# Feed-forward of a two-attention block: maxima in halves, gate biases and turned weights in other banks, first chunk's queries ahead of the second chunk's gates

## The chip, the core and the metric

One core of a Trainium2 chip runs the whole block. Its engines work side by side, each through its own list of instructions in order, and wait for each other by semaphores: TensorE (PE; PEld is its weight load), VectorE (DVE), ScalarE (ACT), GpSimd (POOL), and the queue that starts transfers (SP). The metric is the device time of one execution in microseconds (us), the median over runs. Times of day in this text are us from the start of the profiled span.

## What is computed

Four residual steps on x of 16 sequences of 256 tokens, 128 wide: attention A (16 heads of 64, causal), the feed-forward, attention B (16 heads of 8), and the feed-forward again with the same weights. The change is in the feed-forward alone, which therefore runs twice:

```python
h = gelu(concat([x, slot_mean]) @ w1 + b1)
route_logits = (h @ w2 + b2) / (abs(tau) + 0.1)          # 64 slots for each token
topk_vals, topk_idx = top_k(route_logits, 8)
alpha = scatter of softmax(topk_vals)                    # tokens x 64, 8 not zero
si = einsum('bts,btd->bsd', alpha, x) / alpha.sum(axis=1)
i_r, i_z, i_n = split(si @ Wih.T + bih); h_r, h_z, h_n = split(S @ Whh.T + bhh)
r = sigmoid(i_r + h_r); z = sigmoid(i_z + h_z); n = tanh(i_n + r * h_n)
S_new = (1 - z) * n + z * S
q, k, v = S_new @ wq + bq, S_new @ wk + bk, S_new @ wv + bv
y = S_new + softmax(q @ k.T * scale) @ v                 # over the 64 slots
slot_values = layernorm(y) @ wvp + bvp
x = x + einsum('bts,bsd->btd', alpha, slot_values) @ wo + bo
```

## The kernel before

x lies in SBUF as X, 32 tiles of 128 tokens. The feed-forward splits the 16 sequences into two chunks (c = 0 and 1) of 8 sequences, 16 tiles each. Each chunk goes through the same steps, and the list `F_PLAN` is the one order of all steps of both chunks. Each engine walks `F_PLAN` through its own function (`f_tensor`, `f_scalar`, `f_vector`, `f_gpsimd`) and issues what it has to do for the step; a step for which an engine has no branch is passed over there. So the list sets the order on every engine, and semaphores do the rest. `rep` is 0 in the first feed-forward (some 510 to 589 us) and 1 in the second (800 us to the end). Attention B begins only when the first feed-forward's result is in X, and nothing follows the second but the store of the output.

The steps, with the tiles they write: `hidden` turns the normalized x, multiplies by w1 and applies Gelu (f_xt, f_h). `logits` makes 16 groups of 64 logits, one for each tile, 8 in each of two banks; the order `f_order` puts the first 8 in the first bank. `topa` takes the 8 largest of each group (MAX8, f_v) and subtracts the maximum (f_e); `topb` marks the 8 largest (MATCH_REPLACE, f_z). `expo` is the exponential on ScalarE, `alpha` makes the routing weights (f_al). `read` multiplies the weights with x on TensorE and then turns them (eight transposes, for `out` at the end); ScalarE copies the turned weights to f_alt. `slots` divides by the sum (f_si), `inputs` turns that (f_sit), `wih` puts the gate biases gate_h into two banks by an identity matmul and then multiplies with Wih. `gates` and `candidate` are the tanh steps and `new` makes the new slots (f_sn). `qkv`, `scores`, `probs`, `attend`, `values`, `out` and `add` are the slots' attention, its normalization and the sum back into X.

Each chunk has four PSUM banks B (0 to 3 for chunk 0, 4 to 7 for chunk 1), and two banks L for its logits that belong to the other chunk's B: 6 and 7 for chunk 0, 4 and 5 for chunk 1. In the kernel before, the gate biases and the turned weights go into the same two banks, B[2] and B[3]. So the biases wait until ScalarE has copied the turned weights out:

```python
elif kind == "wih":
    pe.wait_ge(f["alt_ev"], k)
    for n in range(2):
        pe.matmul(B[2 + n][:, :].rearrange("p (b s) -> p b s", s=NS), ident[:, :],
                  gate_h[:, n:n + 1, :].to_broadcast([128, CB, NS]), start=True, stop=False)
```

f_z, f_v and f_sum are one buffer each for both chunks; f_e, f_al, f_alt and all later tiles are one for each chunk.

Of the kernel before, what the change touches and what calls it, by code (L numbers as in the profile page):

```python
# [38 lines left out]
CT = CB * QT  # L39
# [126 lines left out]
def fills_of(steps):  # L166
# [19 lines left out]
          ("topa", 0), ("topb", 0), ("topa", 1), ("expo", 0), ("expo", 1), ("alpha", 0), ("read", 0), ("topb", 1), ("slots", 0),  # L186
          ("inputs", 0), ("wih", 0), ("alpha", 1), ("gates", 0), ("candidate", 0), ("read", 1), ("new", 0), ("slots", 1),
          ("qkv", 0), ("inputs", 1), ("scores", 0), ("wih", 1), ("gates", 1), ("probs", 0), ("candidate", 1), ("attend", 0),
          ("new", 1), ("qkv", 1), ("values", 0), ("scores", 1), ("out", 0), ("probs", 1), ("attend", 1), ("add", 0),
          ("values", 1), ("out", 1), ("add", 1)]  # L190
# [54 lines left out]
def build(nc, x_in, w_in, shapes, scratch, out):  # L245
    ctx = ExitStack()
    with ctx:
# [711 lines left out]

        def f_banks(c):  # L960

            return PS[4 * c:4 * c + 4], (PS[6:8], PS[4:6])[c]
# [30 lines left out]
        def f_tensor(pe, rep):  # L993
            def do(kind, c, k):
# [8 lines left out]
                elif kind == "logits":  # L1003
                    for t in range(CT):
                        if t % 4 == 0:
                            pe.wait_ge(f["gelu"], (k - 1) * GROUPS + t // 4 + 1)
                        o = f_order(t)
                        ins = pe.matmul(L[o // 8][:, (o % 8) * NS:(o % 8 + 1) * NS], f_h[:, t * 128:(t + 1) * 128],
                                        w2s[:, :], start=True, stop=True)
                    ins.then_inc(f["logit_mm"], 1)  # L1010
                elif kind == "read":
# [7 lines left out]
                    ins.then_inc(f["si_mm"], 1)  # L1019
                    for n in range(CT // 2):  # L1020
                        ins = pe.transpose(B[2 + n // 4][:, (n % 4) * 128:(n % 4 + 1) * 128],
                                           v["al"][:, 2 * n:2 * n + 2, :].rearrange("p a s -> p (a s)"), ident[:, :])
# [6 lines left out]
                elif kind == "wih":  # L1029
                    pe.wait_ge(f["alt_ev"], k)  # L1030
                    for n in range(2):
                        pe.matmul(B[2 + n][:, :].rearrange("p (b s) -> p b s", s=NS), ident[:, :],
                                  gate_h[:, n:n + 1, :].to_broadcast([128, CB, NS]), start=True, stop=False)
                    pe.wait_ge(f["sit"], k)
# [3 lines left out]
                elif kind == "qkv":  # L1038
                    pe.wait_ge(f["gates_tanh"], 2 * k)
                    pe.matmul(B[2][:, :].rearrange("p (a d) -> p a d", a=PAIRS), ones[0:1, :],  # L1040
# [21 lines left out]
                elif kind == "attend":  # L1062
# [6 lines left out]
                    ins.then_inc(f["y_mm"], 1)  # L1069
                    pe.matmul(B[2][:, :], ident[:, :], v["sn"][:, :], start=True, stop=False, skip_group_check=True)  # L1070
# [5 lines left out]
                elif kind == "values":  # L1076
# [18 lines left out]
        def hidden_scalar(act, c, k):  # L1095
            for n in range(GROUPS + 1):
# [4 lines left out]
                if n == 0 and c:  # L1101
                    act.wait_ge(f["logit_mm"], k - 1)
# [5 lines left out]
        def f_scalar(act, rep):  # L1108
            def do(kind, c, k):
# [9 lines left out]
                elif kind == "read":  # L1119
                    act.wait_ge(f["alt_mm"], k)  # L1120
                    for n in range(2):
                        ins = act.activation(v["alt"][:, 4 * n:4 * n + 4, :].rearrange("p a s -> p (a s)"), B[2 + n][:, :],
                                             ACT.Copy)
# [11 lines left out]
                elif kind == "qkv":  # L1135
                    act.wait_ge(f["qk_mm"], k)
                    act.activation(v["q"][:, :], B[0][0:DQ, :], ACT.Identity, bias=w["bqk"][0:DQ, :]).then_inc(f["q"], 1)
                    act.wait_ge(f["v_mm"], k)
# [7 lines left out]
                elif kind == "attend":  # L1146
# [4 lines left out]
        def f_vector(dve, rep, chain):  # L1151
# [8 lines left out]
            def do(kind, c, k):  # L1160
# [6 lines left out]
                if kind == "topa":  # L1167
                    dve.wait_ge(f["logit_mm"], k)
                    for t in range(CT):
                        ins = dve.max(f_v8[:, t, :], L[t // 8][:, (t % 8) * NS:(t % 8 + 1) * NS])  # L1170
                    link(ins)
# [6 lines left out]
                elif kind == "topb":  # L1178
                    for t in range(CT):
                        ins = dve.match_replace(f_z[:, t, :], f_v8[:, t, :], L[t // 8][:, (t % 8) * NS:(t % 8 + 1) * NS],  # L1180
                                                TAKEN)
                    link(ins)
# [36 lines left out]
                elif kind == "qkv":  # L1219
# [275 lines left out]
```

## Time and profile before

| what | us |
|---|---|
| median of 3 runs | 886.03 (884.98 to 886.19) |
| the profiled execution | 888.32 |
| its span on the core | 886.2 |
| TensorE busy in the span | 779.7 (88%) |
| VectorE busy in the span | 652.8 (74%) |
| ScalarE busy in the span | 482.5 (54%) |
| GpSimd busy in the span | 418.3 (47%) |

The profiled execution is one of its own, 2.3 us longer than the median; all times of day come from it. TensorE is busy almost throughout attention A (0 to some 510 us) and waits most in the two feed-forwards, where each chunk's steps follow one another. A share of the whole span says little about these two stretches of some 60 us.

### The profile page before, as it was taken

What the parts mean: (1) busy time and instruction counts of PE and PEld (TensorE: products, weight loads), DVE (VectorE), ACT (ScalarE), POOL (GpSimd) and SP (SyncE); (2) the same over time, 40 slices, a digit from 0 to 9 for tenths busy, and PEclk for the clock granted to TensorE, in tenths of its full rate; (3) what the DMA queues carried; (4) which work ended last, traced back from release to release, by engine and by line L of the source; (5) the groups of instructions that cost most, each with busy time, mean ns of one, the idle gap of its engine ahead of it and who ended that gap; (6) DMA issues with size and microseconds to landing.
All of it is one profiled execution on the core that took longest, in us unless ns stands there. A gap on an engine that the chain in (4) does not pass through costs nothing.

```text
span 886.2 us, 25741 instructions
## 1 busy us (share of the span) xinstructions
PE 779.7 (88%) x10372; PEld 599.7 (68%) x10372; DVE 652.8 (74%) x1528; ACT 482.5 (54%) x853; POOL 418.3 (47%) x326
## 2 busy tenths in 40 slices
PE   1899999999999999999999896957899999959695
PEld 0688888888888888888888765534455555535554
DVE  3676667666766676677668777635999999998754
ACT  1587668667866686767676452313344444424331
POOL 1354444444444444444446320013898888893000
PEclk9999999999999999999999996988999999977699
DMA  7000000000000000000000000000122222121002
GB/s 292 1 3 1 0 0 0 0 0 0 0 0 0 0 0 0 0 0 0 0 0 3 1 1 1 1 0 1 13 25 24 24 24 24 19 25 18 1 1 95
DMA packets 71589, 13.26 MB, mean 15 GB/s; under 512 B 66432, under 2 KB 70528, under 8 KB 70912
## 3 DMA queue, kind: packets, MB, share of 16 engines
q1 hardware_dynamic: 71552, 12.76, 6.6%
q8 instruction: 25, 0.41, 0.2%
q14 instruction: 12, 0.10, 0.0%
HBM read 8.56 MB, written 4.19 MB: 14 GB/s over the span
## 4 chain that ended last, share of the span: by engine, by line
PE 66%; DVE 15%; ACT 7%; issue 6%; POOL 3%; DMA 2%; DVEq 0%; SPq 0%; ACTq 0%; POOLq 0%
PE PS L572 6%; PE PS L529 6%; PE PS L361 5%; PE PS L362 4%; PE PS L363 4%; PE PS L441 4%; DVE b_prod L895 3%; PE PS L565 3%; PE PS L551 3%; POOL b_w L943 2%; PE PS L780 2%; PE PS L770 2%; DVE a_nm L655 2%; PE PS L967 2%; PE PS L536 2%
## 5 line engine op out<-in xcount | busy, mean ns | idle before, releaser
L688 POOL TENSOR_TENSOR a_pl<-a_p,a_ph 128x1024 f16<-128x1024 f32 (+1 forms) x128 | 210.5, 1645 | 258.9 <-ACT a_ph L601 258.9
L943 POOL TENSOR_TENSOR b_w<-b_v,b_e 128x2048 f32<-128x2048 f32 x32 | 137.9, 4309 | 13.0 <-ACT b_e L861 13.0
L598 ACT ACTIVATE a_p<-PS 128x1024 f32<-128x1024 f32 (+1 forms) x128 | 103.8, 811 | 73.7 <-PE PS L536 73.6
L655 DVE TENSOR_REDUCE a_nm<-PS 128x4 bf16<-128x512 f32 (+1 forms) x128 | 121.4, 949 | 0.1
L591 ACT ACTIVATE a_qk_h<-PS 128x512 f16<-128x512 f32 x128 | 73.4, 604 | 58.2 <-PE PS L363 57.0
L601 ACT ACTIVATE a_ph<-PS 128x1024 f16<-128x1024 f32 (+1 forms) x128 | 103.1, 805 | 0.0
L895 DVE TENSOR_TENSOR b_prod<-PS,b_qt 128x512 f32<-128x512 f32 x128 | 80.3, 678 | 18.3 <-PE PS L772 17.6
L644 DVE TENSOR_TENSOR a_qk_l<-PS,a_qk_h 128x512 f16<-128x512 f32 x128 | 87.0, 681 | 3.4 <-ACT a_qk_h L591 3.4
L384 POOL TENSOR_TENSOR veps<-mv,eps 128x2 f32<-128x2 f32 (+1 forms) x52 | 11.2, 215 | 148.3 <-DVE mv L1244 119.8
L361 PE MATMUL PS<-xhl,a_wqk_h 128*128 128x256 f16 x256 | 71.3, 279 | 8.3 <-ACT xhl L589 7.5
L551 PE MATMUL PS<-a_vh,a_ph 128*128 128x65 f16 x768 | 77.6, 195 | 0.1
L551 PEld LDWEIGHTS PS<-a_vh,a_ph 128*128 128x128 f16 x768 | 70.0, 97 | 11.1 <-issue 9.6
L553 PE MATMUL PS<-a_vl,a_ph 128*128 128x64 f16 x768 | 77.4, 193 | 0.0
L555 PE MATMUL PS<-a_vh,a_pl 128*128 128x65 f16 x768 | 77.1, 194 | 0.0
L651 DVE TENSOR_TENSOR a_vl<-PS,a_vh 128x512 f16<-128x512 f32 x64 | 44.3, 692 | 41.1 <-ACT a_vh L594 41.1
L910 DVE TENSOR_REDUCE b_s<-b_w 128x128 f32<-128x2048 f32 x32 | 72.7, 2276 | 0.4 <-POOL b_w L943 0.4
L363 PE MATMUL PS<-xhl,a_wqk_l 128*128 128x256 f16 x256 | 70.9, 277 | 0.0
L362 PE MATMUL PS<-xhl,a_wqk_h 128*128 128x256 f16 x256 | 70.9, 277 | 0.0
L555 PEld LDWEIGHTS PS<-a_vh,a_pl 128*128 128x128 f16 x768 | 70.9, 98 | 0.0
L553 PEld LDWEIGHTS PS<-a_vl,a_ph 128*128 128x128 f16 x768 | 70.8, 99 | 0.0
L770 PE MATMUL PS<-b_kh,w_rolls 128*128 128x256 f16 x256 | 64.2, 281 | 1.3 <-ACT b_kl L839 1.0
L772 PE MATMUL PS<-b_kl,w_rolls 128*128 128x256 f16 x256 | 63.5, 279 | 0.0
(232 smaller groups left out, 2027.4 us busy)
## 6 DMA issues: line engine op xcount, KB each, us to landing
scratch_dram<-b_o SPq DMA_DIRECT2D x32, 64.0 KB, 4.1
b_y<-scratch_dram SPq DMA_DIRECT2D x16, 128.0 KB, 2.0
out_dram<-X SPq DMA_DIRECT2D x2, 1024.0 KB, 3.9
w_rest<-rest_dram SPq DMA_DIRECT2D x1, 1862.0 KB, 15.2
X<-x_dram SPq DMA_DIRECT2D x1, 1792.0 KB, 11.2
w_first<-first_dram SPq DMA_DIRECT2D x1, 1600.0 KB, 6.9
w_rolls<-rolls_dram SPq DMA_DIRECT2D x1, 544.0 KB, 15.5
X<-x_dram SPq DMA_DIRECT2D x1, 256.0 KB, 3.4
```

The source lines that it names most:

```text
L361: pe.matmul(dst, ah, bh, start=start, stop=False, skip_group_check=True)
L362: pe.matmul(dst, ah, bl, start=False, stop=False, skip_group_check=True)
L363: return pe.matmul(dst, al, bh, start=False, stop=stop, skip_group_check=True)
L551: pe.matmul(O[q][:, h * W:(h + 1) * W], ph[:, nx, par, pair, at], a_vh[:, (g - 1) % GA, k, h, :], start=first, stop=False, skip_group_chec ...
L553: pe.matmul(O[q][:, h * W:h * W + EA], ph[:, nx, par, pair, at], a_vl[:, (g - 1) % GA, k, h, :], start=False, stop=False, skip_group_check ...
L555: ins = pe.matmul(O[q][:, h * W:(h + 1) * W], pl[:, nx, par, pair, at], a_vh[:, (g - 1) % GA, k, h, :], start=False, stop=h == 3 and k == ...
L598: act.activation((a_p0, a_p1)[j][:, me, :, :, :].rearrange("p a h q -> p a (h q)"), TT[:, :, 0:512 - 256 * j], ACT.Exp, scale=EA ** -0.5)
L601: act.activation((a_ph0, a_ph1)[j][:, me, :, :, :].rearrange("p a h q -> p a (h q)"), TT[:, :, 0:512 - 256 * j], ACT.Exp, scale=EA ** -0.5 ...
L655: dve.tensor_reduce(a_nm[:, nx, j, :].rearrange("p (a h) -> p a h", a=2)[:, :, 0:2], MM[:, :, 0:256 * (j + 1)].rearrange("p a (h k) -> p a ...
L688: pool.tensor_tensor(*(n[:, g % 2, :, :, :].rearrange("p a h q -> p (a h q)") for n in (pl, p, ph)), ALU.subtract).then_inc(a_split, 1)
L895: dve.tensor_tensor(b_prod[:, j, :, :], ROLLED[j % 3][:, :].rearrange("p (e t) -> p e t", e=2), b_qt[:, 1 - par, :].unsqueeze(1).to_broadc ...
L943: pool.tensor_tensor(b_w8[:, j, :, :, :], rolled_values(par, j, 0, H), rolled_exps(par, j, 0, H), ALU.mult).then_inc(b_weighed, 1)
```

## The change

In words, by the list and the code:

- `topa` and `topb` are cut up: `findl` and `findh` take the maxima of the first and the second 8 tiles, `shift` subtracts, `dropl` and `droph` mark. TensorE signals its logits twice, after 8 tiles and after 16. Chunk 1's `findl` stands ahead of chunk 0's `alpha`; its `findh`, `shift` and `dropl` follow `alpha` of chunk 0, and `droph` follows `slots` of chunk 0.
- The gate biases become a step of their own, `pre`, ahead of `read` of chunk 0 and behind `read` of chunk 1.
- The turned weights become a step of their own, `alt`, in other banks (`ALT`: 6 and 7 for chunk 0, 0 and 3 for chunk 1). `pre` of chunk 1 therefore waits for the copy of chunk 0's turned weights, `alt` of chunk 1 for the inputs and gates of chunk 0, and `qkv` of chunk 0 for the copy of chunk 1's turned weights.
- `qkv`, `scores` and `probs` of chunk 0 stand ahead of `gates` of chunk 1, and `qkv` and `scores` on TensorE ahead of `wih` of chunk 1. `keys` (VectorE's f_k) and `keepv` (ScalarE's copy f_v of the values) become steps of their own, as on ScalarE the copy in `alt` and the one in `turned`.
- `attend` is cut into `attend` and `turned`, `values` into `vmul` and `values`; `vmul` of chunk 0 stands ahead of `qkv` of chunk 1.

```diff
@@ F_PLAN @@
-          ("topa", 0), ("topb", 0), ("topa", 1), ("expo", 0), ("expo", 1), ("alpha", 0), ("read", 0), ("topb", 1), ("slots", 0),
-          ("inputs", 0), ("wih", 0), ("alpha", 1), ("gates", 0), ("candidate", 0), ("read", 1), ("new", 0), ("slots", 1),
-          ("qkv", 0), ("inputs", 1), ("scores", 0), ("wih", 1), ("gates", 1), ("probs", 0), ("candidate", 1), ("attend", 0),
-          ("new", 1), ("qkv", 1), ("values", 0), ("scores", 1), ("out", 0), ("probs", 1), ("attend", 1), ("add", 0),
-          ("values", 1), ("out", 1), ("add", 1)]
+          ("findl", 0), ("findh", 0), ("shift", 0), ("dropl", 0), ("droph", 0), ("findl", 1), ("expo", 0), ("alpha", 0),
+          ("pre", 0), ("read", 0), ("findh", 1), ("shift", 1), ("expo", 1), ("dropl", 1), ("alt", 0), ("slots", 0),
+          ("inputs", 0), ("droph", 1), ("wih", 0), ("alpha", 1), ("gates", 0), ("candidate", 0), ("read", 1), ("pre", 1),
+          ("slots", 1), ("inputs", 1), ("alt", 1), ("new", 0), ("qkv", 0), ("keys", 0), ("keepv", 0), ("scores", 0), ("wih", 1),
+          ("probs", 0), ("gates", 1), ("candidate", 1), ("attend", 0), ("turned", 0), ("new", 1), ("vmul", 0), ("qkv", 1), ("keys", 1),
+          ("values", 0), ("keepv", 1), ("scores", 1), ("out", 0), ("probs", 1), ("attend", 1), ("turned", 1), ("add", 0),
+          ("vmul", 1), ("values", 1), ("out", 1), ("add", 1)]
...
+        ALT = [PS[6:8], PS[0:4:3]]
...
@@ f_tensor @@
                         ins = pe.matmul(L[o // 8][:, (o % 8) * NS:(o % 8 + 1) * NS], f_h[:, t * 128:(t + 1) * 128],
                                         w2s[:, :], start=True, stop=True)
+                        if t == CT // 2 - 1:
+                            ins.then_inc(f["logit_mm"], 1)
                     ins.then_inc(f["logit_mm"], 1)
...
                     ins.then_inc(f["si_mm"], 1)
+                elif kind == "alt":
+                    if c:
+                        pe.wait_ge(f["sit"], k - 1)
+                        pe.wait_ge(f["gates_tanh"], 2 * (k - 1))
                     for n in range(CT // 2):
-                        ins = pe.transpose(B[2 + n // 4][:, (n % 4) * 128:(n % 4 + 1) * 128],
+                        ins = pe.transpose(ALT[c][n // 4][:, (n % 4) * 128:(n % 4 + 1) * 128],
...
-                elif kind == "wih":
-                    pe.wait_ge(f["alt_ev"], k)
+                elif kind == "pre":
+                    if c:
+                        pe.wait_ge(f["alt_ev"], k - 1)
                     for n in range(2):
                         pe.matmul(B[2 + n][:, :].rearrange("p (b s) -> p b s", s=NS), ident[:, :],
                                   gate_h[:, n:n + 1, :].to_broadcast([128, CB, NS]), start=True, stop=False)
+                elif kind == "wih":
                     pe.wait_ge(f["sit"], k)
...
                 elif kind == "qkv":
                     pe.wait_ge(f["gates_tanh"], 2 * k)
+                    pe.wait_ge(f["alt_ev"], k if c else k + 1)
...
+                elif kind == "turned":
                     pe.matmul(B[2][:, :], ident[:, :], v["sn"][:, :], start=True, stop=False, skip_group_check=True)
...
-                elif kind == "values":
+                elif kind == "vmul":
                     pe.wait_ge(f["yt"], k)
...
@@ f_vector @@
-                if kind == "topa":
-                    dve.wait_ge(f["logit_mm"], k)
-                    for t in range(CT):
+                if kind in ("findl", "findh"):
+                    high = kind == "findh"
+                    dve.wait_ge(f["logit_mm"], 2 * (k - 1) + 1 + high)
+                    for t in range(8 * high, 8 * high + 8):
                         ins = dve.max(f_v8[:, t, :], L[t // 8][:, (t % 8) * NS:(t % 8 + 1) * NS])
-                    link(ins)
+                    if high:
+                        link(ins)
+                elif kind == "shift":
...
-                elif kind == "topb":
-                    for t in range(CT):
+                elif kind in ("dropl", "droph"):
+                    high = kind == "droph"
+                    for t in range(8 * high, 8 * high + 8):
...
-                elif kind == "qkv":
+                elif kind == "keys":
```

How it moves VectorE's instructions behind the first chunk's marks (f_z), in each feed-forward. Before:

```order
L1180 MATCH_REPLACE f_z<-f_v,PS 128x64 x16
L1170 MAX f_v<-PS 128x8 x16
L1172 TENSOR_TENSOR f_e<-f_v 128x16x8
L1175 TENSOR_TENSOR f_e<-PS,f_v 128x8x64 x2
L1185 TENSOR_REDUCE f_sum<-f_e 128x16
L1186 RECIPROCAL f_sum<-f_sum 128x16
L1187 SCALAR_TENSOR_TENSOR f_al<-f_z,f_e 128x1024
L1189 TENSOR_TENSOR f_al<-f_al,f_sum 128x1024
L1180 MATCH_REPLACE f_z<-f_v,PS 128x64 x16
L1195 TENSOR_SCALAR f_den<-PS 128x2 x2
```

And of the change:

```order
L1199 MATCH_REPLACE f_z<-f_v,PS 128x64 x16
L1186 MAX f_v<-PS 128x8 x8
L1205 TENSOR_REDUCE f_sum<-f_e 128x16
L1206 RECIPROCAL f_sum<-f_sum 128x16
L1207 SCALAR_TENSOR_TENSOR f_al<-f_z,f_e 128x1024
L1209 TENSOR_TENSOR f_al<-f_al,f_sum 128x1024
L1186 MAX f_v<-PS 128x8 x8
L1190 TENSOR_TENSOR f_e<-f_v 128x16x8
L1193 TENSOR_TENSOR f_e<-PS,f_v 128x8x64 x2
L1199 MATCH_REPLACE f_z<-f_v,PS 128x64 x8
L1215 TENSOR_SCALAR f_den<-PS 128x2 x2
```

The four instructions of chunk 0's `alpha` (f_sum, f_al) now stand behind 8 maxima of chunk 1 instead of 16 maxima and three subtractions.

TensorE from the second chunk's logits on, in each feed-forward. Before (w_first is the pack that holds the identity, so f_al with f_xs is `read`, and f_al with w_first the turning of the weights; gate_h are the gate biases, f_sit the inputs, and ones the bias of v):

```order
L1008 MATMUL PS<-w2s,f_h 128x64 x16
L1016 MATMUL PS<-f_xs,f_al 64x129 x16
L1021 MATMUL PS<-w_first,f_al 128x128 x8
L1027 MATMUL PS<-w_first,f_si 128x128 x4
L1032 MATMUL PS<-gate_h,w_first 128x512 x2
L1036 MATMUL PS<-f_sit,w_rest 128x512 x3
L1016 MATMUL PS<-f_xs,f_al 64x129 x16
L1021 MATMUL PS<-w_first,f_al 128x128 x8
L1040 MATMUL PS<-w_rest,ones 128x512
L1043 MATMUL PS<-f_sn,w_rest 64x512
L1045 MATMUL PS<-w_rest,f_sn 128x128 x4
L1027 MATMUL PS<-w_first,f_si 128x128 x4
```

And of the change:

```order
L1012 MATMUL PS<-w2s,f_h 128x64 x16
L1043 MATMUL PS<-gate_h,w_first 128x512 x2
L1022 MATMUL PS<-f_xs,f_al 64x129 x16
L1031 MATMUL PS<-w_first,f_al 128x128 x8
L1037 MATMUL PS<-w_first,f_si 128x128 x4
L1048 MATMUL PS<-f_sit,w_rest 128x512 x3
L1022 MATMUL PS<-f_xs,f_al 64x129 x16
L1043 MATMUL PS<-gate_h,w_first 128x512 x2
L1037 MATMUL PS<-w_first,f_si 128x128 x4
L1031 MATMUL PS<-w_first,f_al 128x128 x8
L1053 MATMUL PS<-w_rest,ones 128x512
L1056 MATMUL PS<-f_sn,w_rest 64x512
```

The biases of chunk 0 now stand ahead of `read`, and ahead of the bias of `qkv` (ones) stand the biases, inputs and turned weights of chunk 1.

ScalarE between the first chunk's exponential of the scores (f_s) and its copy of the turned result (f_yt). Before:

```order
L1142 ACTIVATE f_s<-f_s 128x256
L1131 ACTIVATE f_r<-PS 128x512
L1131 ACTIVATE f_zg<-PS 128x512
L1145 ACTIVATE f_pt<-PS 128x512
L1134 ACTIVATE f_n<-f_n,w_rest 128x512
L1148 ACTIVATE f_yt<-PS 128x512
```

And of the change:

```order
L1157 ACTIVATE f_s<-f_s 128x256
L1160 ACTIVATE f_pt<-PS 128x512
L1145 ACTIVATE f_r<-PS 128x512
L1145 ACTIVATE f_zg<-PS 128x512
L1148 ACTIVATE f_n<-f_n,w_rest 128x512
L1163 ACTIVATE f_yt<-PS 128x512
```

The copy f_pt, on which chunk 0's `attend` waits, now stands ahead of chunk 1's two gates.

## Rows read from the trace of the kernel before

**Rows 1.** Chain that ended last, second feed-forward: start, us, engine, tile, line, count.

```profile
822.06 4.16 PE PS L1008 x32
...
828.54 0.29 DVE f_e L1172
...
830.03 0.20 DVE f_sum L1185
...
838.55 1.09 ACT f_alt L1122 x2
...
839.69 1.98 PE PS L1032 x4
```

**Rows 2.** TensorE in order of time, with its idle time ahead and the releaser.

```profile
832.91 3.71 PE L1016 MATMUL PS<-f_xs,f_al 128*64 128x129 f32 x32 [6.71 <-DVE f_al L1189]
```

**Rows 3.** VectorE in order of time, second feed-forward.

```profile
826.31 2.20 DVE L1170 MAX8 f_v<-PS 128x8 f32<-128x64 f32 x16 [4.20 <-PE PS L1008]
...
836.74 0.23 DVE L1195 TENSOR_SCALAR f_den<-PS 128x2 f32<-128x2 f32 x2 [0.70 <-PE PS L1016]
...
837.21 0.76 DVE L1201 TENSOR_TENSOR f_si<-PS,f_den 128x256 f32<-128x256 f32 x2
...
853.47 0.85 DVE L1234 TENSOR_TENSOR f_p<-f_s,f_rs 64x256 f32<-64x256 f32 x2
...
863.59 0.74 DVE L1221 TENSOR_SCALAR f_k<-PS,w_rest 32x512 f32<-32x512 f32 x1 [1.17 <-PE PS L1043]
```

**Rows 4.** Groups by line, 826 to 887 us: busy us, mean ns of one.

```profile
L1180 DVE MATCH_REPLACE8 f_z<-f_v,PS 128x64 f32<-128x64 f32 x16 | 3.2, 216 | 0.0
```

**Rows 5.** ScalarE in order of time, second feed-forward.

```profile
824.09 1.17 ACT L1118 ACTIVATE f_e<-f_e 128x1152 f32<-128x1152 f32 x1
...
860.84 0.60 ACT L1148 ACTIVATE f_yt<-PS 128x512 f32<-128x512 f32 x1 [3.28 <-PE PS L1073]
```

**Rows 6.** Chain that ended last, further on in the second feed-forward.

```profile
844.25 1.92 PE PS L1016 x32
846.17 1.02 PE PS L1021 x8
847.19 1.05 PE PS L1040 x2
848.25 1.00 PE PS L1043 x2
849.25 1.09 PE PS L1045 x8
...
850.77 0.61 PE PS L1054 x16
...
853.30 2.58 PE PS L1036 x6
855.87 0.45 PE PS L1060 x4
...
864.64 0.91 PE PS L1080 x8
...
865.65 1.13 DVE f_so L1251 x4
```

**Rows 7.** Stretches: TensorE busy us and count, granted clock (PEclk, share of 2.4 GHz).

```profile
core 0: us, PE busy (x), PEclk, DMA share, GB/s
814.95:818.35 3.40, 3.40 (x11) 0.50 0.00 0
825.20:826.20 1.00, 1.00 (x6) 0.50 0.00 0
...
832.90:838.70 5.80, 5.79 (x42) 0.50 0.01 3
838.90:878.00 39.10, 33.18 (x233) 1.00 0.02 6
```

**Rows 8.** ScalarE in order of time, first feed-forward.

```profile
530.95 1.17 ACT L1118 ACTIVATE f_e<-f_e 128x1152 f32<-128x1152 f32 x1
```

**Rows 9.** Chain that ended last, first feed-forward.

```profile
572.71 1.13 DVE f_so L1251 x4
```

More of the change, by code:

```diff
@@ L1101, in hidden_scalar @@
                 if n == 0 and c:
-                    act.wait_ge(f["logit_mm"], k - 1)
+                    act.wait_ge(f["logit_mm"], 2 * (k - 1))
                 if n >= 1:
@@ L1118, in do @@
                     act.activation(v["e"][:, :, :], v["e"][:, :, :], ACT.Exp).then_inc(f["logit_exp"], 1)
-                elif kind == "read":
+                elif kind == "alt":
                     act.wait_ge(f["alt_mm"], k)
                     for n in range(2):
-                        ins = act.activation(v["alt"][:, 4 * n:4 * n + 4, :].rearrange("p a s -> p (a s)"), B[2 + n][:, :],
-                                             ACT.Copy)
+                        ins = act.activation(v["alt"][:, 4 * n:4 * n + 4, :].rearrange("p a s -> p (a s)"),
+                                             ALT[c][n][:, :], ACT.Copy)
                     ins.then_inc(f["alt_ev"], 1)
@@ L1137, in do @@
                     act.activation(v["q"][:, :], B[0][0:DQ, :], ACT.Identity, bias=w["bqk"][0:DQ, :]).then_inc(f["q"], 1)
+                elif kind == "keepv":
                     act.wait_ge(f["v_mm"], k)
@@ L1145, in do @@
                     act.activation(v["pt"][:, :], B[0][:, :], ACT.Copy).then_inc(f["pt"], 1)
-                elif kind == "attend":
+                elif kind == "turned":
                     act.wait_ge(f["yt_mm"], k)
@@ L1177, in do @@
                     ins.then_inc(f["shifted"], 1)
-                elif kind == "topb":
-                    for t in range(CT):
+                elif kind in ("dropl", "droph"):
+                    high = kind == "droph"
+                    for t in range(8 * high, 8 * high + 8):
                         ins = dve.match_replace(f_z[:, t, :], f_v8[:, t, :], L[t // 8][:, (t % 8) * NS:(t % 8 + 1) * NS],
                                                 TAKEN)
-                    link(ins)
+                    if high:
+                        link(ins)
                 elif kind == "alpha":
```

## Prediction

> **What bounds the kernel now.** I read the page first, then the chain that ended last in the two feed-forwards, then each engine in order of time there. The change leaves both attentions as they are, so only some 60 us per feed-forward can move, and there no engine is full. What counts is the chain: which wait ends last.
>
> In the second feed-forward TensorE stands idle for 6.71 us ahead of `read` [rows 2]. The chain shows why. The second chunk's logits run from 822.06 to 826.22, and only then come that chunk's 16 maxima (2.20 us, after 4.20 us in which VectorE waited for the logits) and its subtractions (828.54 to 830.03), and behind them, in VectorE's queue, chunk 0's `alpha` (830.03 to 832.91) [rows 1 to 3]. `alpha` of chunk 0 needs none of this: its exponentials ended at 824.09 + 1.17 = 825.26 [rows 5]. A second wait follows: the biases of `wih` start at 839.69, after ScalarE's 1.09 us copy of the turned weights, and take 1.98 us ahead of Wih's product [rows 1].
>
> TensorE's clock matters too. It was granted at half rate (1.2 of 2.4 GHz) in the last microsecond of the logits, with TensorE busy all of it, and over 832.9 to 838.7 [rows 7]; `read` of chunk 0 took 3.71 us there, that of chunk 1 at full rate 1.92 [rows 2, 6].
>
> **The change, step by step,** for the second feed-forward, from 825.26 on.
>
> *VectorE.* The first 8 groups of logits end near the middle of 822.06 to 826.22, so `findl` of chunk 1 (half of 2.20 us, 1.1) lies between 824.1 and 825.3, in VectorE's old wait; `alpha` of chunk 0 starts at 825.3 instead of 830.03, 4.7 earlier. VectorE is then without a pause: `alpha` 2.88, `findh` 1.1, `shift` 1.49, `dropl` 1.6 (half of the 3.2 of the marks, rows 4), `slots` from 836.74 to 837.97, so 1.23, `droph` 1.6, `alpha` of chunk 1 2.88 [rows 1, 3, 4]. With 0.1 for handoffs these 12.8 us end at 838.2. The halves add no instruction, only one signal.
>
> *`pre`, `read`, `alt` on TensorE.* The biases leave the path: from 826.25 they lie in TensorE's old wait, at half rate some 3.8 us (1.98 times the 1.93 between 3.71 and 1.92), to 830.05. `read` then needs 1.92 to 3.71 us, and `slots` cannot start before 825.3 + 2.88 + 1.1 + 1.49 + 1.6 = 832.4 for VectorE's sake. So `read` is in time if the clock is back by 830 (end 832.0), and 1.4 us late if all of it is at half rate (833.8). Which? After chunk 0's logits, with no idle time between, half rate held over 814.95 to 818.35 and went while TensorE was busy; after the idle stretch it held for 5.8 us of work, 832.9 to 838.7 [rows 7]. By the first nothing is lost, by the second 2 us of `read` run at half rate and it ends at 832.9, 0.5 late. I take 0.25 late for each feed-forward, and 0 and 1.4 as ends. The transposes of `alt` (1.02) and their copy (1.09) lie under `dropl` and `slots`. If that cover were gone they would cost 2.1.
>
> The Trainium skill (TensorE: Matmul & The Clock Gate, Part 1, The HAM clock gate) says that half rate is the default, which activity lifts and idle time brings back. By it alone, `pre` in the idle stretch would keep the clock at full rate and the 0.25 would be 0, 0.5 us less in all; the rows show half rate already ahead of the idle stretch, and the sum goes by them.
>
> *`wih` of chunk 0* follows its inputs at some 834.8 and ends its 2.58 us at 837.4, under `alpha` of chunk 1, which now is the bound. `candidate` of chunk 0 waits behind that `alpha` in VectorE's queue; nobody on the path waits for it, since `new` is ready (843.5) before TensorE asks for it.
>
> *From `read` of chunk 1 on.* It starts at 838.25 instead of 844.25. Behind it on TensorE: `read` 1.92, `pre` 1.9 (its row in rows 1 at full rate), `inputs` 0.45 (as the four transposes of L1060), `alt` 1.02 [rows 1, 6]; that is 843.55. Here the change adds a wait: `qkv` of chunk 0 needs the copy of chunk 1's turned weights, 1.09 and two handoffs more, 844.7. The bias of v (1.05) follows, and the product for queries and keys starts at 845.75, where before it was 848.25 [rows 6]. The gain is down from 6.0 to 2.5. All of TensorE is queued behind that wait, and through it ScalarE's queries and VectorE's keys.
>
> *Queries and scores ahead of `wih` of chunk 1.* 1.00 + 1.09 + 0.61 = 2.70 give 848.45 for the scores, before 851.38 [rows 6]. The softmax took from there to 854.32, 2.94 [rows 3]; now it ends at 851.4, while `wih` of chunk 1 (2.58) lies under it. Before, the transposes of `probs` stood behind that `wih` until 855.87 [rows 6]; now they start at 851.45. The gain is 4.4. ScalarE's gates of chunk 1 now queue behind the copy f_pt; they end at some 853.7, and `candidate` of chunk 1 at 854.65, just before `attend`'s statistics want VectorE at 854.7. That cover is thin, 0.1 us.
>
> *`vmul` ahead of `qkv` of chunk 1.* The copy f_yt ended at 860.84 + 0.60 and is 4.4 earlier, 857.05 [rows 5]. `vmul` 0.91, the bias 1.05, queries and keys 1.00, f_k 0.74 [rows 3, 6] with handoffs give 860.95 for the first f_so, before 865.65. The gain is 4.7. From there on both kernels have the same order of the same steps: softmax, `attend`, `add`, `values`, `out`, `add`, store.
>
> *First feed-forward.* Its exponentials end at 530.95 + 1.17 = 532.12 [rows 8]. The same way from `alpha` to the first f_so (860.95 - 825.30 = 35.65) gives 567.8, before 572.71 [rows 9]: 4.9. Attention B waits for this result, so it moves earlier as a whole.
>
> The sum: 4.7 + 4.9 less twice 0.25 is 9.1 us. The profiled execution's span goes from 886.2 to 877.1 (its own 888.32 to 879.2), and the median, 2.3 below the profiled execution, from 886.03 to 876.9.
>
> **Rivals.** (a) *Half rate lasts longer.* All of `read` at half rate in both (1.4 late each), or half rate once more in the sparse stretch 833 to 838, where Wih's 2.58 us would come near 5 and pass `alpha` by some 1.5. This gives back 1 to 4: 878 to 881. For it speaks that 5.8 us of work at half rate followed the idle stretch; against it, that over 838.9 to 878 the clock stayed at 1.00 with TensorE busy 33.18 of 39.10 us in short bursts [rows 7].
>
> (b) *The early maxima don't come early,* so the change does not do what it says: `findl` waits to the end of the logits, 826.22, and `alpha` starts at 827.4, 2.1 later in each: 881.1. Against it: the signal comes after 8 tiles, and the logits of one tile follow one another evenly.
>
> (c) *Slower.* The clock falls in the new gaps between `read` of chunk 0 and chunk 0's scores (832 to 848), because each piece of TensorE's work there is now short and a wait stands between. On the path there lie `read`, `pre`, `inputs`, `alt`, the bias, queries, values and scores, 1.92 + 1.9 + 0.45 + 1.02 + 1.05 + 1.00 + 1.09 + 0.61 = 9.0 us at full rate. At half rate they cost 9.0 more, in both feed-forwards 18: 895. It decides from half of that work on, 4.5 us of it at half rate in each, where the gain is gone. For it speaks that the clock fell under the logits though TensorE was busy; against it, again, 1.00 over 838.9 to 878, where waits as long stand between. The Trainium skill (TensorE: Matmul & The Clock Gate, HAM oscillation) tells of kernels in which short bursts between waits fall back to half rate each time; no stretch after 838.9 here shows that.
>
> (d) *More is gained:* at full rate from 828 on, with handoffs shorter than I count, or `qkv`'s new wait hidden: above 10 us, 875 to 876.
>
> **How the numbers follow.** The forecast (876 to 878) has 0.71, (a) 0.13, (b) 0.04, (d) 0.06. (c) in full has 0.03, and half of it, no change, 0.03. The range takes in the forecast, (d)'s upper end and most of (a): 875.2 to 879.8. Faster by more than 0.2% (1.8 us, about what a measurement of this kernel can tell from no change) comes from all but (c): 0.94; same 0.03, slower 0.03.
>
> **What the changed profile would show.** VectorE: `alpha` of chunk 0 within 0.1 us of the end of its exponential, and no wait of over 1 us from there to `candidate`. TensorE: `pre` right behind the logits at 1.9 us a half, `read` behind it with no wait for f_al, the wait of 6.7 gone. The half clock gone before `slots`. A new wait of some 1.2 us for f_alt ahead of the bias of `qkv` of chunk 0. Chunk 0's transposes of `probs` released by VectorE's f_p, not by TensorE's own queue. The time from the end of chunk 0's exponential to the first f_so at 35.7 to 36.2 us in both feed-forwards. Wrong would be: half rate behind 833, `attend` late behind chunk 1's `candidate`, or attention B taking up the first feed-forward's gain.

## The result: less gained than forecast, and why

| | before | after |
|---|---|---|
| median, us | 886.09 (884.98 to 886.19 in 5 runs, and one of 4103.6) | 882.35 (879.83 to 885.47, 6 runs) |
| the profiled execution | 888.32 | 883.05 |
| its span | 886.2 | 881.0 |

The ratio, which leaves out the run of 4103.6 us, is 0.996 [0.9942, 0.9979]: faster, by 3.7 us where 9.1 were forecast, and above the range. Below, the **path** is the time from the end of chunk 0's exponential to the first f_so, the test that the forecast set (35.7 to 36.2 us).

The chain of waits after the change, second feed-forward (start, us, what):

```profile
820.79 1.17 ACT f_e L1132
821.96 0.02 issue
821.99 0.30 DVE f_sum L1205
...
832.07 5.28 PE PS L1048 x6
837.35 1.92 PE PS L1022 x32
839.27 1.91 PE PS L1043 x4
841.18 0.44 PE PS L1037 x4
841.62 0.89 PE PS L1031 x8
...
842.53 1.09 ACT f_alt L1136 x2
...
843.76 1.10 PE PS L1053 x2
...
860.40 1.12 DVE f_so L1271 x4
```

`alpha` of chunk 0 starts 0.03 us behind its exponential; [rows 1] had 16 maxima and three subtractions between. But Wih of chunk 0 (L1048), forecast at 2.58 us, took 5.28 (TensorE in order of time gives it 2.84 at full rate in this kernel, 2.74 before), and `read` of chunk 1 stood behind it: 837.35 - 821.96 is 15.4 us from the exponential's end, where the forecast has 838.25 - 825.26 = 13.0. The path is 860.40 - 821.96 = 38.44 (before 40.39 [rows 5, 6]); in the first feed-forward it is 39.82 (before 40.59 [rows 8, 9]). That is 2.7 us of gain; the other 2.5 of the profiled difference lie outside the two paths, in stretches where the change moves nothing that the time waits for. Of these, 1.26 us lie just ahead of the second path: from the start of chunk 0's logits to its exponential it took 13.22 us before, with the half-rate stretch of 814.95 to 818.35 in it [rows 7], and 11.96 after, with none. What the forecast argued is therefore only 2.7 of the 5.2 us.

TensorE in order of time, second and then first feed-forward (in brackets the idle time ahead and its releaser):

```profile
824.95 1.99 PE L1022 MATMUL PS<-f_xs,f_al 128*64 128x129 f32 x32 [0.70 <-DVE f_al L1209]
...
830.26 1.12 PE L1037 MATMUL PS<-w_first,f_si 128*128 128x128 f32 x4 [2.30 <-DVE f_si L1221]
832.07 5.28 PE L1048 MATMUL PS<-f_sit,w_rest 128*128 128x512 f32 x6 [0.69 <-ACT f_sit L1141]
```

```profile
540.46 4.31 PE L1048 MATMUL PS<-f_sit,w_rest 128*128 128x512 f32 x6 [0.69 <-ACT f_sit L1141]
...
551.19 1.09 PE L1053 MATMUL PS<-w_rest,ones 1*128 1x512 f32 x2 [1.27 <-ACT f_alt L1136]
...
555.85 5.15 PE L1048 MATMUL PS<-f_sit,w_rest 128*128 128x512 f32 x6
```

And stretches of both feed-forwards (TensorE busy, granted clock), as [rows 7] of before:

```profile
820.00:830.10 10.10, 7.26 (x67) 1.00 0.01 2
830.60:836.60 6.00, 5.31 (x10) 0.50 0.00 0
837.30:860.40 23.10, 20.25 (x132) 1.00 0.00 1
540.20:543.30 3.10, 2.84 (x4) 0.50 0.00 0
543.70:553.30 9.60, 8.33 (x56) 1.00 0.00 0
553.90:560.20 6.30, 6.30 (x26) 0.50 0.01 3
```

The wait of 6.71 us ahead of `read` [rows 2] is 0.70, and `read` runs at full rate (1.99, before 3.71). In its place there is a wait of 2.30 ahead of the inputs, for VectorE, and from its end on the clock is at half (1.2 GHz), under the inputs and Wih. In the first feed-forward it falls twice: just ahead of Wih of chunk 0, and once more ahead of Wih of chunk 1, with TensorE busy all of that stretch.

VectorE shows the same from the other side:

```profile
833.52 1.23 DVE L1209 TENSOR_TENSOR f_al<-f_al,f_sum 128x1024 f32<-128x1024 f32 x1
834.81 0.69 DVE L1226 SCALAR_TENSOR_TENSOR f_t<-f_r,hn_half 128x512 f32<-128x512 f32 x1
837.46 0.69 DVE L1230 TENSOR_TENSOR f_n<-PS,f_t 128x512 f32<-128x512 f32 x1 [1.96 <-PE PS L1048]
```

Chunk 1's `alpha` ends at 834.75, so `read` of chunk 1 could have started there; it waited 2.6 us for TensorE.

### The profile page after: what moved, and what is told of

Its sections match the earlier page's. It is cut to its first block, busy times and chain, and to the rows that moved or that the text cites. A ratio compares the mean times of both kernels' runs of the same rounds, so it can differ in the third digit from the quotient of the medians.

```text
span 881.0 us, 25747 instructions
## 1 busy us (share of the span) xinstructions
PE 778.7 (88%) x10372; PEld 595.6 (68%) x10372; DVE 652.8 (74%) x1528; ACT 482.1 (55%) x853; POOL 418.3 (47%) x326
## 2 busy tenths in 40 slices
DMA packets 71589, 13.26 MB, mean 15 GB/s; under 512 B 66432, under 2 KB 70528, under 8 KB 70912
## 4 chain that ended last, share of the span: by engine, by line
PE 64%; DVE 14%; ACT 8%; issue 7%; POOL 4%; DMA 3%; DVEq 0%; SPq 0%; ACTq 0%; POOLq 0%
PE PS L574 6%; PE PS L531 6%; PE PS L363 5%; PE PS L365 4%; PE PS L364 4%; PE PS L443 3%; POOL b_w L945 3%; PE PS L553 3%; PE PS L567 3%; DVE b_prod L897 2%; DVE a_nm L657 2%; PE PS L782 2%; PE PS L772 2%; PE PS L538 2%; ACT a_ph L603 2%
## 6 DMA issues: line engine op xcount, KB each, us to landing
w_rest<-rest_dram SPq DMA_DIRECT2D x1, 1862.0 KB, 15.4
```

## Experiments

Theory C: the forecast's steps hold, and the clock, fallen under Wih in the waits that the change opens, takes the difference. Theory W: the other banks and the new order give time back whatever the clock is. The kernel before stood at 886.34, 886.3 and 885.38 us beside the first four, the next four and the last three. Added products multiply zero weights in half precision (512 columns). They add zeros to a bank that holds gate biases, or write to one whose content is not needed, so the result stays as it is.

**The changed kernel again.**

> The changed kernel once more, nothing left out. Theory C (clock): what is missing from the forecast is TensorE at half rate on Wih's products, and where the half rate falls differs from execution to execution. Then the runs spread as before, some 880 to 885.5 us, and in the profile the time above 877 is the excess of the two Wih products of each feed-forward over 2.6 us each, plus what of the queries and scores runs at half rate, within 1 us. Theory W (waits): the new order itself costs it, in waits (for the copy of the turned weights, in VectorE's queue); then half rate in other places moves the time by less than 1 us and Wih at 2.6 us leaves it at 881 or more.

881.47 us, ratio 0.9935 [0.9921, 0.9948]; paths 37.24 and 38.40, Wih of chunk 0 4.54 and 5.25, Wih of chunk 1 2.84 in both. Its half rate in the second feed-forward:

```profile
828.60:835.30 6.70, 5.88 (x10) 0.50 0.00 0
```

The fall on Wih of chunk 0 repeats; that on chunk 1's does not. As C expected, the time above 877 (4.5 us) is the excess of the four Wih products over 2.6 us each (5.1) within 1 us.

**The waits filled.** 21 added products in each feed-forward.

```diff
                 elif kind == "read":
+                    if c:
+                        pe.wait_ge(f["alt_ev"], k - 1)
+                    fill(pe, 2 if c else 3, PS[6] if c else B[2], fresh=c == 1)
...
                 elif kind == "inputs":
+                    if c == 0:
+                        fill(pe, 9, B[2])
...
                 elif kind == "wih":
+                    if c == 0:
+                        fill(pe, 2, B[2])
...
                 elif kind == "qkv":
+                    if c == 0:
+                        fill(pe, 5, PS[6])
```

> The changed kernel, with 21 short products by zero weights (fp16, 512 columns, some 0.21 us each at full rate) in each feed-forward, added to banks that hold the gate biases, in TensorE's waits ahead of read, inputs, wih and qkv of chunk 0; the result is unchanged. Theory C: granted clock 1.00 from the second chunk's logits to the last out in both feed-forwards, Wih's products 2.6 us in all four places, 876 to 878.5 us, and the runs within 1.5 us of each other. Theory W: the waits stand where they stood, 881 to 883 us whatever the clock does.

876.67 us (876.04 to 878.16), ratio 0.9882 [0.9867, 0.9897]; paths 35.97 and 35.96. Second feed-forward:

```profile
829.54 2.84 PE L1061 MATMUL PS<-f_sit,w_rest 128*128 128x512 f32 x6 [0.26 <-ACT f_sit L1156]
```

```profile
801.00:818.00 17.00, 16.75 (x95) 1.00 0.00 1
818.00:855.80 37.80, 35.36 (x228) 1.00 0.00 1
```

The granted clock is 1.00 over both paths, and Wih takes 2.84 in all four places. With the clock held, path and time are the forecast's (35.7 to 36.2, 876.9). Added were products of zeros and one wait (for the copy of chunk 0's turned weights, ahead of `read` of chunk 1). Neither can shorten a path except through the clock, so the clock is the cause of the miss in the paths. The runs spread over 2.1 us, where C expected at most 1.5.

**Chunk 0's biases back behind its turned weights,** the rest of the change kept.

```diff
-          ("pre", 0), ("read", 0), ... ("alt", 0), ("slots", 0),
+          ("read", 0), ... ("alt", 0), ("pre", 0), ("slots", 0),
```

> The changed kernel with one step moved: the gate biases of chunk 0 stand behind its turned weights, not ahead of read. TensorE's wait then lies between the logits and read, and the 2.3 us behind the turned weights are filled with the biases. Theory C: half rate, if any, falls on read and the biases, which have 2 us to spare, and not on Wih: 877.5 to 880 us. Theory W: the order of the rest is the same, so 881 to 883 us.

881.33 us, ratio 0.9939 [0.9926, 0.9953]. The paths did what C says, 36.34 and 36.51, Wih 2.84 everywhere; half rate lay on `read` of chunk 0:

```profile
824.70 3.71 PE L1022 MATMUL PS<-f_xs,f_al 128*64 128x129 f32 x32 [2.08 <-DVE f_al L1209]
```

There it costs little (0.4 to 0.5 of path beside the filled kernel), since VectorE is busy with `findh`, `shift` and `dropl` meanwhile. The time did not follow: 881.33 is above what C expected, and in W's range. In the profiled execution a further half-rate stretch lies ahead of the path, under the second chunk's hidden layer, where the repeat of the changed kernel had full rate:

```profile
811.60:814.60 3.00, 3.00 (x8) 0.50 0.00 0
```

From the first f_so of one feed-forward to the exponential's end of the next it took 253.34 us, against 251.75. Why it stands there in this kernel is open.

**Halves alone:** maxima in halves and the early `alpha`, with banks and order of before behind it.

```diff
-        ALT = [PS[6:8], PS[0:4:3]]
+        ALT = [PS[2:4], PS[6:8]]
...
+          ("inputs", 0), ("pre", 0), ("droph", 1), ("wih", 0), ("alpha", 1), ... ("read", 1), ("alt", 1), ("new", 0), ("slots", 1),
+          ("qkv", 0), ... ("inputs", 1), ("scores", 0), ("pre", 1), ("wih", 1), ("gates", 1), ("probs", 0), ...
```

> One part alone: the maxima and marks in halves, with chunk 1's first maxima ahead of chunk 0's alpha; turned weights, gate biases, queries and scores in the banks and in the order of the kernel before. Read of chunk 1 then starts 4.6 us earlier than before in each feed-forward and the rest of TensorE's work follows without the wait for the copy. Theory C: TensorE has no pause over 1 us behind read of chunk 0, so Wih runs at full rate except where the wait ahead of read leaves half rate behind: 877 to 879.5 us. Theory W with the other banks as the cause of the loss gives the same 877 to 879.5 but with the changed kernel's loss standing in waits for f_alt; if the halves give less than half of the 9 us, 882 us or more, the early alpha is not the main gain at all.

878.09 us (877.11 to 879.01), ratio 0.9901 [0.9885, 0.9916]; paths 34.69 and 35.60, Wih 2.74 everywhere. One part of the change gives more than the whole (0.9935 in the repeat timed beside it). The clock fell here too, but ahead of `read`:

```profile
821.40:827.80 6.40, 4.98 (x39) 0.50 0.01 3
828.00:855.40 27.40, 25.41 (x152) 1.00 0.00 1
```

And from `read` of chunk 1 to the first f_so it needs 21.5 us, as before, where the filled kernel needs 23.1 at full clock. That is W.

**Halves alone, filled:** 8 added products ahead of `read` of chunk 0.

```diff
                 elif kind == "read":
+                    if c == 0:
+                        fill(pe, 8, B[2], fresh=True)
                     pe.wait_ge(f["alpha"], k)
```

> The kernel of halves alone (878.09 us) with 8 zero-weight half-precision products of 512 columns ahead of chunk 0's read in each feed-forward; nothing left out. Theory C+W (the clock cost the change 2 to 4 us, and its other banks and order give back some 1.5 us in each feed-forward whatever the clock is): read of chunk 0 falls from 3.5 to 3.7 us to 1.9 to 2.0, Wih of chunk 0 stays at 2.6 to 2.9, from the end of chunk 0's exponential to the first f_so 33.5 to 34.8 us (36.0 in the whole change with its waits filled), time 874.5 to 876.5 us: faster than the whole change with its waits filled (876.7), with less of the change. Rival C alone (the clock is the only thing that went wrong, the order costs nothing): path 36 us, 878 to 880 us.

877.53 us, ratio 0.9895 [0.9877, 0.9913]; paths 35.60 in both: no shorter than unfilled, and the expectation of 33.5 to 34.8 missed.

```profile
818.26 3.62 PE L1001 MATMUL PS<-xhl,fill_w 128*128 128x512 f16 x8
821.81 2.95 PE L1031 MATMUL PS<-f_xs,f_al 128*64 128x129 f32 x32
```

The clock had already fallen under the logits, so a product took 0.45 us, and all 8 together held up `read`: no wait stands ahead of it any more. Time is at the filled kernel's, so this neither confirms nor refutes the order's price; the 21.5 behind `read` of chunk 1 stands again (table below).

**The rest without the halves:** VectorE waits for all logits and finds all maxima ahead of chunk 0's `alpha`, as before.

```diff
-                    dve.wait_ge(f["logit_mm"], 2 * (k - 1) + 1 + high)
+                    dve.wait_ge(f["logit_mm"], 2 * k)
...
+          ("findl", 1), ("findh", 1), ("shift", 1), ("expo", 0), ("expo", 1), ("alpha", 0), ("pre", 0), ("read", 0), ("dropl", 1), ("droph", 1), ...
```

> The change without its halves: other banks, early gate biases and the new order of TensorE, but VectorE waits for all logits, finds all maxima of both chunks ahead of chunk 0's alpha and drops chunk 1's behind it, as before. Nothing left out. Theory W (the other banks and the order give nothing, or cost): alpha of chunk 0 starts some 4.7 us behind its exponential as before, path 39.5 to 43 us (40.4 to 40.6 before), 884 to 890 us. The forecast's own terms for this part (5.1 us less the alt copy's wait of 2.5 per feed-forward, beside the 4.7 of the early maxima): path some 38 to 39 us, 881 to 883.5 us.

889.68 us, ratio 1.0033 [1.0019, 1.0047]: slower than before; paths 41.09 and 42.61. The wait for f_alt is there, and half rate follows under chunk 1's Wih:

```profile
831.43 3.71 PE L1023 MATMUL PS<-f_xs,f_al 128*64 128x129 f32 x32 [4.93 <-DVE f_al L1210]
...
847.39 1.10 PE L1054 MATMUL PS<-w_rest,ones 1*128 1x512 f32 x2 [1.26 <-ACT f_alt L1137]
```

```profile
849.60:856.00 6.40, 6.40 (x28) 0.50 0.01 3
```

The forecast's own terms (881 to 883.5) missed. Two parts of the change pull in opposite directions: its halves alone save 8 us, the rest alone costs 3.4. Much of that cost is the clock again: behind `read` of chunk 1 it needs 24.74 and 25.90 us (table below), where full rate gives 23.12. Without these 1.6 and 2.8 us its paths would be some 39.5 and 39.8, an estimate, and so shorter than before.

**The kernel before, filled:** 16 added products ahead of `read` of chunk 0, nothing else.

```diff
                 elif kind == "read":
+                    if c == 0:
+                        fill(pe, 16, B[2], fresh=True)
                     pe.wait_ge(f["alpha"], k)
```

> The kernel before, with 16 zero-weight half-precision products of 512 columns in the 6.7 us that TensorE waits ahead of chunk 0's read, and nothing else changed or left out. Theory C: the clock rises ahead of the read, which falls from 3.7 to 1.9 to 2.0 us in each feed-forward; path 38.4 to 39.0 us, 882 to 883.5 us. Rival (the clock is nothing that a filled wait alters, or the products themselves delay the read): read 3.5 or more, 885.5 to 888 us.

885.03 us, ratio 0.9979 [0.9968, 0.999]; paths 38.01 and 38.57, `read` of chunk 0 1.99 in both. The paths became 2.6 and 1.8 us shorter, one in and one below C's 38.4 to 39.0, but the time fell by only 1.3, short of the 882 to 883.5. In its profiled execution 1.6 us were lost ahead of the first path, where it took 14.82 us from the logits to the exponential (13.25 before). So the clock alone is not where the halves' gain comes from.

**The change's front, the order of before behind it,** and 14 added products.

```diff
-        ALT = [PS[6:8], PS[0:4:3]]
+        ALT = [PS[6:8], PS[6:8]]
...
+          ("pre", 0), ("read", 0), ... ("read", 1), ("alt", 1), ("new", 0), ("slots", 1), ("qkv", 0), ... ("inputs", 1), ("scores", 0), ("pre", 1), ("wih", 1), ...
```

> Halves, chunk 0's biases early and its turned weights in banks 6 and 7 as in the change; behind chunk 0's gates the order and banks of before (turned weights of chunk 1 right behind its read in banks 6 and 7, its biases behind scores of chunk 0, no wait for the alt copy ahead of the queries); 14 zero-weight products in chunk 0's waits. Nothing left out. Theory C+W: exponential to read of chunk 1 12.8 us as in the whole change filled, read of chunk 1 to first f_so 21.4 to 21.6 us as in halves alone (23.1 in the whole change), path 34.2 to 34.5 us, 873.5 to 875.5 us. Rival C alone: no faster than the whole change with its waits filled, path 36 us, 876 to 878 us.

876.34 us (875.95 to 879.08), ratio 0.9894 [0.9873, 0.9915]; paths 36.49 and 34.57. The second feed-forward (12.83, then 21.73) is within 0.15 us of what was expected. The time is not: it lies in the rival's 876 to 878, above 873.5 to 875.5. In the first feed-forward the clock fell ahead of the biases:

```profile
531.76 3.73 PE L1053 MATMUL PS<-gate_h,w_first 128*128 128x512 f32 x4
535.28 1.49 PE L1001 MATMUL PS<-xhl,fill_w 128*128 128x512 f16 x3
536.70 2.29 PE L1031 MATMUL PS<-f_xs,f_al 128*64 128x129 f32 x32
```

`read` came 2.9 us behind its `alpha` (which ended at 533.78), after the slow biases and the added products.

**The changed kernel with two waits filled,** those of 2.30 and 0.69 us between `alt` and Wih of chunk 0 (of the filled kernel's products the 9 and the 2 alone).

```diff
                 elif kind == "inputs":
+                    if c == 0:
+                        fill(pe, 9, B[2])
...
                 elif kind == "wih":
+                    if c == 0:
+                        fill(pe, 2, B[2])
```

> The changed kernel with zero-weight half-precision products in two waits alone: 9 ahead of chunk 0's inputs (a wait of 2.3 us that opened when the gate biases moved out of it) and 2 ahead of Wih of chunk 0; nothing left out. Theory C' (these two waits are what lets the clock fall on Wih): Wih of chunk 0 2.7 to 2.9 us in both feed-forwards, path 35.9 to 36.5 us, 876.5 to 878.5 us. Rival (the clock falls for the sum of all waits, the one ahead of the queries too): a half-rate stretch stays somewhere between the exponential and the first f_so, path 37 to 39 us, 879 to 881.5 us.

879.9 us (876.59 to 883.22), ratio 0.994 [0.9916, 0.9963]; paths 35.95 and 38.76. Wih of chunk 0 is at 2.84 in both. In the second feed-forward the clock fell later, behind the wait for f_alt:

```profile
837.06 1.09 PE L1063 MATMUL PS<-w_rest,ones 1*128 1x512 f32 x2 [1.27 <-ACT f_alt L1146]
...
841.70 5.18 PE L1058 MATMUL PS<-f_sit,w_rest 128*128 128x512 f32 x6
```

```profile
839.80:846.30 6.50, 6.50 (x27) 0.50 0.01 3
```

So theory C' holds for Wih of chunk 0, and its rival for the time and for Wih of chunk 1. The two waits that are filled here are what slowed Wih of chunk 0. What slows Wih of chunk 1 is probably the new wait ahead of the queries: in every trace of a kernel with the old order, which lacks it, that product takes 2.74. No run fills this wait alone.

**Front and order of before, filled in two places ahead of chunk 0's gates and in the wait for a DMA ahead of the second feed-forward** (9, 2 and 16 products, none ahead of `read`).

```diff
                 elif kind == "yt":
+                    if isinstance(i, int) and i == NB // 2 and par == 0:
+                        for _ in range(16):
+                            pe.matmul(dst[:, :], fill_w[:, :], xhl[:, :, :].rearrange("p a t -> p (a t)"), start=True, stop=True, ...)
                     pe.wait_ge(b_loaded, 16 * (b - 1))
```

> The kernel with the change's front and the banks and order of before behind it, zero-weight products ahead of chunk 0's inputs (9) and Wih (2), none ahead of its read, and 16 of them in the 7.9 us in which TensorE waits for a DMA ahead of the second feed-forward. Nothing left out. Theory: path 34.2 to 35.4 us in both, and the work from the DMA's landing to the second feed-forward's exponential at full clock, 1 to 2.5 us shorter: 872 to 875 us. Rival (what is gained there waits for another engine): 876 to 877 us as without.

876.31 us (874.13 to 876.89), ratio 0.9883 [0.9863, 0.9903]; paths 34.56 in both, the shortest of all. The products ahead of the second feed-forward brought nothing:

```profile
786.18 4.18 PE L801 MATMUL PS<-xhl,fill_w 128*128 128x512 f16 x16
794.14 0.69 PE L805 MATMUL PS<-w_first,b_y 128*128 128x128 f32 x2 [3.78 <-DMA b_y<-scratch_dram]
```

```profile
784.00:786.50 2.50, 2.50 (x11) 0.50 0.02 7
787.50:793.50 6.00, 2.86 (x14) 1.00 0.39 44
795.00:800.50 5.50, 5.50 (x20) 0.50 0.42 48
```

The clock rose under them, 3.78 us of the wait were left behind them, and the work after it ran at half rate all the same. The time is the rival's, but its reason, a wait for another engine, was not put to the test, since the clock was not held.

**The same front and order, nothing added.**

```diff
-        ALT = [PS[6:8], PS[0:4:3]]
+        ALT = [PS[6:8], PS[6:8]]
...
+          ("read", 1), ("alt", 1), ("new", 0), ("slots", 1), ("qkv", 0), ... ("scores", 0), ("pre", 1), ("wih", 1), ...
```

> The change's front (halves, early gate biases, turned weights of chunk 0 in banks 6 and 7), the banks and order of before behind chunk 0's gates, no added products; nothing left out. Theory C' (the early gate biases alone open the waits in which the clock falls): Wih of chunk 0 over 3.5 us in at least one feed-forward, read of chunk 1 to first f_so 21.4 to 21.8 us, path 35.5 to 38 us, 877.5 to 880.5 us. Rival (the other banks and order behind are what lets it fall): Wih 2.7 to 2.9 us in both, path 34.2 to 34.6 us, 874.5 to 876.5 us.

878.7 us, ratio 0.9923 [0.9902, 0.9944]; paths 35.41 and 36.84, Wih of chunk 0 4.37 and 5.48:

```profile
826.17 0.98 PE L1037 MATMUL PS<-w_first,f_si 128*128 128x128 f32 x4 [2.29 <-DVE f_si L1220]
827.83 5.48 PE L1048 MATMUL PS<-f_sit,w_rest 128*128 128x512 f32 x6 [0.69 <-ACT f_sit L1140]
```

```profile
826.60:833.10 6.50, 5.81 (x9) 0.50 0.00 0
```

With the old order behind, the fall on Wih of chunk 0 stays. It comes from the early biases: taken out from between `alt` and `wih`, they leave TensorE with a wait of 2.29 us there. The wait of 0.69 behind it stands with the biases late too, where Wih took 2.84.

The path in two pieces, first and second feed-forward, from the starts of the exponential (and its 1.17 us), of `read` of chunk 1 and of the first f_so in each trace:

| kernel | exponential to `read` of chunk 1 | from there to first f_so | path |
|---|---|---|---|
| before | 19.12, 18.92 | 21.47, 21.47 | 40.59, 40.39 |
| after | 13.89, 15.32 | 25.93, 23.12 | 39.82, 38.44 |
| after, filled | 12.85, 12.85 | 23.12, 23.11 | 35.97, 35.96 |
| biases late | 13.22, 13.39 | 23.12, 23.12 | 36.34, 36.51 |
| halves alone | 13.21, 14.14 | 21.48, 21.46 | 34.69, 35.60 |
| rest alone | 16.35, 16.71 | 24.74, 25.90 | 41.09, 42.61 |
| before, filled | 16.54, 17.11 | 21.47, 21.46 | 38.01, 38.57 |
| two waits filled | 12.83, 12.83 | 23.12, 25.93 | 35.95, 38.76 |
| front, old order, filled | 12.83, 12.83 | 21.73, 21.73 | 34.56, 34.56 |
| the same, bare | 13.94, 15.38 | 21.47, 21.46 | 35.41, 36.84 |

At full clock the second piece is 21.5 to 21.7 in the old order and 23.1 in the new, in every execution: 1.4 to 1.6 us given back in the path. At half rate over Wih of chunk 1 it is up to 25.9.

## Why the forecast failed, step by step

**The failed step: Wih of chunk 0 "ends its 2.58 us at 837.4, under `alpha` of chunk 1".** It took 5.28 and 4.31 us in the profiled executions (5.25 and 4.54 in the repeat), ended behind `alpha`, and held up `read` of chunk 1. The forecast had this as rival (a), at 0.13 and 1 to 4 us for both feed-forwards; it gave back 1.0 and 2.5 in the first piece (13.89 and 15.32 against 12.85), and another 2.8 under Wih of chunk 1 in the first feed-forward (25.93 against 23.12), where the forecast had half rate only within (c). Together that is 6.3 us, the 39.82 + 38.44 - 35.97 - 35.96 of the two paths; the median missed by 5.4. In the repeat the paths lost 3.7, and the median missed by 4.6. With the clock held, the path lies within the forecast's 35.7 to 36.2. The forecast's own sign of being wrong came too: half rate behind 833 on its clock.

**Why (a) was priced low.** The argument against it was the clock of 1.00 over 838.9 to 878, with waits in it [rows 7]. Under (c) it adds that waits as long stand there, and this is a misreading. The longest wait that the trace of before shows TensorE in that stretch is 1.29 us, at its end; all others are at most 0.74, and between `alt` and Wih of chunk 0 there was one of 0.52:

```profile
839.69 1.98 PE L1032 MATMUL PS<-gate_h,w_first 128*128 128x512 f32 x4 [0.52 <-ACT f_alt L1122]
...
877.90 2.06 PE L1089 MATMUL PS<-f_so,f_alt 64*128 64x128 f32 x32 [1.29 <-DVE f_so L1251]
```

In that stretch TensorE still had the biases between `alt` and Wih; the change takes them out of exactly the place that the forecast then held to be safe, and a wait of 2.30 opens. The biases "leave the path" without cost only while something else keeps TensorE busy: they were cover for the clock. The Trainium skill (TensorE: Matmul & The Clock Gate, A second HAM failure mode: psum-queue depth-cycling) tells of a kernel whose clock goes back and forth for small idles between groups of products. The trace agrees in so far as a short wait was enough: the fall came at the end of the 2.30 us in the second feed-forward, and in the wait of 0.69 behind it in the first, with none as long as the 6.71 of before.

**`alpha` early, VectorE without a pause:** right. `alpha` of chunk 0 starts 0.03 us behind its exponential, that of chunk 1 ends 834.75 - 821.96 = 12.8 us behind it, as forecast. Rival (b) is out. Only chunk 0's `candidate` then waits 1.96 us, for the slow Wih.

**`pre` and `read`:** the half-clock loss of 0.25 did not come: `pre` took 1.94, `read` 1.99. Half rate, which [rows 7] shows there, appears under Wih instead.

**The wait for f_alt ahead of `qkv`:** forecast at some 1.2, measured 1.27, and its fall of the gain from 6.0 to 4.7 is the filled kernel's (6.3 and 6.1, then 4.6 and 4.4). The order's price of 1.6 us was thus in the sum; the forecast did not ask what the halves would give without it. They give more alone: 878.09.

**`probs`:** in the second feed-forward VectorE's f_p released its transposes, as forecast; in the first they came behind the slow Wih of chunk 1.

**Rival (c)** did not come: the kernel is faster, though half rate came back in a place that it named. **What stays open** is the part outside the paths: the profiled spans less their two paths are 802 to 806 us, and half rate placed differently there accounts for some. From the start of chunk 0's logits to its exponential, for one, it takes 11.95 or 13.22 us in the second feed-forward and 13.2 to 13.3 or 14.8 in the first, where the changed kernel had 13.26 once and 14.81 in its repeat. The second's 13.22 came in both traces without the change and with the biases late; whether by chance is open. So totals follow the paths within some 2 us either way only, and the three filled kernels (876.31, 876.34, 876.67) are not told apart, though their paths differ by up to 2.8 us. The order's price is thus shown in the path and not in the time, and that the filled change meets the forecast's 876.9 within 0.3 us is in part luck.

## What to carry over

An instruction moved out of the path into an idle stretch may have been what kept TensorE's clock up where it stood; look at what waits are left in the place that it leaves, and price the next long product behind them at half rate. Time the parts of a change alone: here the halves alone (0.9901) beat the whole (0.996, and 0.9935 in the repeat), whose other parts alone cost 3.4 us. Where a wait can't be removed, products with zero weights can hold the clock (0.9882); they gave nothing where they ended 3.78 us before the wait did, or stood in front of the next step themselves.

## What the runs showed of the hardware

- The clock can fall while TensorE is busy without a pause: 6.50 of 6.50 us at 0.50 in the kernel with two waits filled, the last wait (1.27 us) having ended 2.7 us earlier.
- The same instructions met it in different places: 4.31 and 5.28 for Wih of chunk 0 in one execution, and 5.15 and 2.84 for Wih of chunk 1. The Trainium skill (TensorE: Matmul & The Clock Gate, Part 1, The HAM clock gate) says of a kernel's start that how many products run slow differs from run to run. The repeat (2.84 in both) agrees, for a place well within the kernel.
- A half-rate stretch costs by what it meets: 0.4 to 0.5 us on `read` of chunk 0, where VectorE is busy meanwhile, up to 2.5 on Wih of chunk 0, and 2.8 on Wih of chunk 1.
